# Norms 1 and 2 turned by VectorE blocks and DRAM transfers; items spread over five slots

**Profiler page.** One profiled execution on the slowest core, in us unless ns is written; L12 is line 12 of the kernel. 1 busy time (PEld: TensorE's weight loads), 2 busy tenths in 40 slices (PEclk: granted clock), 3 DMA queues, 4 the chain that ended last, 5 costly groups with the idle time before them and its releaser, 6 DMA issues.

```text
span 652.7 us, 13026 instructions
## 1 busy us (share of the span) xinstructions
PE 629.9 (97%) x4598; PEld 568.5 (87%) x4598; DVE 530.0 (81%) x1495; ACT 400.8 (61%) x693; POOL 297.9 (46%) x279
## 2 busy tenths in 40 slices
PE   8788989999999999999999999999999999999996
PEld 8677879889889899898898899899899988889885
DVE  6767989878978879879878878788888788988576
ACT  2746647557657566576566576576675665675563
POOL 4442367678433233333223423322432475786643
PEclk9979999999999999999999999999999999999999
DMA  8920000000102002022002021001020010000003
GB/s 288 313 110 2 1 22 30 25 24 30 54 1 66 1 2 66 2 66 65 1 0 57 7 64 48 17 2 39 27 66 17 1 30 20 18 26 21 21 2 130
DMA packets 29175, 29.03 MB, mean 44 GB/s; under 512 B 3265, under 2 KB 24769, under 8 KB 29122
## 3 DMA queue, kind: packets, MB, share of 16 engines
q1 hardware_dynamic: 26640, 24.12, 11.7%
q0 software_dynamic: 2048, 4.20, 2.2%
q10 hardware_dynamic: 434, 0.02, 0.1%
HBM read 17.85 MB, written 10.49 MB: 43 GB/s over the span
## 4 chain that ended last, share of the span: by engine, by line
PE 86%; DVE 6%; ACT 3%; POOL 2%; issue 1%; DMA 1%; DVEq 0%; ACTq 0%
PE psY L440 25%; PE psT L347 12%; PE psH L352 7%; PE psH L353 6%; PE psH L354 6%; PE psM L537 6%; PE psM L486 6%; PE psT L481 6%; PE psS L512 5%; DVE st L717 1%; PE psS L411 1%; DVE hid L976 1%; PE psS L520 1%; DVE qsum L1079 1%; PE psS L525 1%
## 5 line engine op out<-in xcount | busy, mean ns | idle before, releaser
L440 PEld LDWEIGHTS psY<-w_all,hid 128*128 128x128 f32 x1536 | 195.5, 191 | 18.6 <-issue 8.0
L440 PE MATMUL psY<-w_all,hid 128*128 128x128 f32 (+1 forms) x1536 | 203.4, 276 | 0.2 <-DVE X L948 0.2
L1166 POOL TENSOR_TENSOR rstd<-veps,minus_half 128x8 f32<-128x8 f32 x52 | 85.9, 1652 | 181.0 <-DVE veps L734 180.9
L976 DVE TENSOR_TENSOR hid<-psH,hsl 128x512 f32<-128x512 f32 x192 | 131.1, 684 | 33.7 <-ACT hsl L629 30.9
L629 ACT ACTIVATE hsl<-psH 128x512 f32<-128x512 f32 x192 | 114.3, 596 | 53.0 <-PE psH L354 50.4
L647 ACT ACTIVATE xh<-X,shift,rstd 128x128 f32<-128x128 f32 x280 | 116.9, 487 | 0.4 <-POOL shift L1169 0.3
L1220 POOL TENSOR_TENSOR xn_lo<-xn,xn_hi 128x512 fp32r<-128x512 f32 x46 | 57.8, 1278 | 101.3 <-DVE xn_hi L985 101.3
L352 PE MATMUL psH<-xn_hi,w_hi 128*128 128x512 f32 x184 | 86.1, 468 | 4.1 <-POOL xn_lo L1220 1.6
L717 DVE BATCH_NORM_STATS2 st<-X 128x6 f32<-128x128 f32 x384 | 80.6, 278 | 0.1
L353 PE MATMUL psH<-xn_hi,w_lo 128*128 128x512 f32 x184 | 72.9, 396 | 0.0
L354 PE MATMUL psH<-xn_lo,w_hi 128*128 128x512 f32 x184 | 72.5, 394 | 0.0
(11 more groups left out here) (153 smaller groups left out, 1048.3 us busy)
## 6 DMA issues: line engine op xcount, KB each, us to landing
wb<-expert_rows SPq DMA_DIRECT2D x40, 128.0 KB, 2.1
w_all<-in_w_dram SPq DMA_DIRECT2D x12, 256.0 KB, 4.8
sorted_x<-zeros SPq DMA_DIRECT2D x5, 512.0 KB, 6.4
xs<-sorted_x SPq DMA_DIRECT2D x10, 256.0 KB, 2.9
sorted_y<-ys SPq DMA_DIRECT2D x10, 256.0 KB, 2.4
xraw<-in_x_dram SPq DMA_DIRECT2D x4, 512.0 KB, 5.9
out_dram<-xraw SPq DMA_DIRECT2D x3, 512.0 KB, 2.6
expert_rows<-expert_all SPq DMA_DIRECT2D x1, 1024.0 KB, 8.1
```

The costliest lines, as they stand in the source:

```text
L440: last = nc.tensor.matmul(tile(psY, t), tile(hid[:, i % NC, :], t), of_layer(w2_all, l, c * D, D), start=(c == 0 and t == 0), stop=(c == N ...
L976: nc.vector.tensor_tensor(hid[:, i % NC, :], psH[:, i % 2, :], hsl[:, i % 2, :], ALU.max) \
L1166: nc.gpsimd.tensor_tensor(rstd[:, norm, :], veps[:, norm, :], minus_half[:, :], ALU.pow) \
```

**Old kernel.**

| | before |
|---|---|
| median of the timed runs | 653.16 us |
| the profiled execution | 654.56 us, span 652.7 us |
| busy over the span: TensorE / VectorE / ScalarE / GpSimd | 629.9 / 530.0 / 400.8 / 297.9 us |
| busy in the 100 us from 300 to 400: the same four | 99.97 / 82.36 / 62.97 / 33.71 us |
| granted TensorE clock, 300 to 400 us | 1.00 |
| busy share of the DMA engines, 300 to 400 us | 0.11 |
| chain that ended last, by engine | TensorE 86%, VectorE 6%, ScalarE 3%, GpSimd 2% |

**Task.**

```python
# x: 4 batches of 1024 tokens of 128 features, float32; 6 layers, 8 heads, hidden size 512
x = layernorm(x)                                    # input, no weights
for i in range(6):
    xn = layernorm(x, ln1_w[i], ln1_b[i])           # norm 1
    q, k, v = xn @ wq[i], xn @ wk[i], xn @ wv[i]
    q = softmax(q, axis=feature); k = softmax(k, axis=token)
    x = (q @ (k.T @ v per head)) @ wo[i] + bo[i] + x
    xn = layernorm(x, ln2_w[i], ln2_b[i])           # norm 2
    h = xn @ w1[i]; h = where(h >= 0, h, 0.01 * h)
    x = h @ w2[i] + x
# beside it: a router and 8 experts on the normalised input, g = silu(...); out = x_raw + s * g
```

**Modification.** Norm 1 (all but that of item 0) and norm 2 (all but that of the last item) are no longer turned by TensorE. VectorE transposes the matrix in blocks of 32x32 within its partitions' quadrants, one DMA writes the 128x1024 result to DRAM, four DMAs read it back, each into one quadrant of 32 partitions, and ScalarE writes it out, as before, in the order of tokens. An item now spans five slots, from s = n to s = n + 4: norm 1 in the first; keys, queries and softmaxes in the second; the attention's last matmul and norm 2 in the third; the feed-forward part in the fourth; its last four output chunks in the fifth. Every engine has a new order. ScalarE now normalises all eight tiles of norm 1 (VectorE did four of them) and makes the high part of norm 2 (VectorE did). The scaled copies of `wk` and `wv` and the per-layer bias matmuls are replaced by direct use of the weights and by bias work done once, in slot 1. The loop over layers is unrolled in full.

```diff
+        def by_block(a):
+            return a.rearrange("p (t i d) -> p i t d", i=NQ, d=Q)     # NQ = 4, Q = 32
+        def by_tile(a):
+            return a.rearrange("p (j t x) -> p t j x", j=NQ, x=Q)
...
+            def quadrants(dst, through, name):                         # SyncE
+                for i in range(NQ):
+                    sp.dma_start(dst[i * Q:(i + 1) * Q, :].rearrange("d (j x) -> d j x", j=NQ),
+                                 through.rearrange("(j d) (i x) -> i d j x", j=NQ, i=NQ)[i]).then_inc(sig(name), 16)
+            def feature_major1(n):
+                if there(n) and n > 0:
+                    sp.wait_ge(sig("blocks1_ready"), n)
+                    wait(sp, "turned1_ready", 16 * NQ * (n - 1))
+                    sp.dma_start(through1, blocks1[:, :]).then_inc(sig("through1_ready"), 16)
+                    sp.wait_ge(sig("through1_ready"), 16 * n)
+                    wait(sp, "xnT_ready", n)
+                    quadrants(turned1, through1, "turned1_ready")
+            def slot(s):
+                groups(s)
+                feature_major2(s - 2)
+                feature_major1(s)
...
-                if norm2 and attn:                                     # TensorE
-                    norm2_transposes(n, attn)
...
-                if norm1_next(l, j):
...
-                    transposes(psT, xh1[:, (j + 1) % 2, :]).then_inc(sig("t1_done"), 1)
...
+            def slot(s):
+                attention(s - 2)
...
+                output(s - 4, 4)
+                if group_of(s) is not None:
+                    turn_rows(group_of(s))
+                output(s - 4, 5, 6, 7)
+                hidden(s - 3, 0, 1)
+                if group_of(s) is not None:
+                    apply_expert(group_of(s))
+                keys(s - 1)
+                queries(s - 1)
...
+                hidden(s - 3, 2, 3)
+                keys_by_token(s - 1)
...
+                output(s - 3, 0, 1)
+                last_norm2_by_feature(s - 2)
+                key_sums(s - 1)
...
+                output(s - 3, 2)
+                hidden(s - 3, 4)
+                context(s - 1)
+                hidden(s - 3, 5)
+                output(s - 3, 3)
+                mixing(s - 1)
+                queries_by_feature(s - 1)
...
+                hidden(s - 3, 6, 7)
...
+            def attention_input(n):                                    # ScalarE
...
+                        act.wait_ge(sig("turned1_ready"), 16 * NQ * n)
+                        nc.scalar.activation(natural(xnT[:, :]), by_tile(turned1[:, :]), ACT.Identity,
+                                             bias=param(1, n), scale=param(0, n)).then_inc(sig("xnT_ready"), 1)
...
+            def slot(s):
+                slope(s - 4, 6, 7)
+                hidden_input(s - 3)
...
+                attention_input(s - 1)
...
+                slope(s - 3, 0, 1)
+                norm2(s - 2, 0)
+                norm2(s - 2, 1)
+                norm2(s - 2, 2)
+                exp_keys(s - 1)
+                slope(s - 3, 2)
+                norm2(s - 2, 3)
+                slope(s - 3, 3)
...
+                keys_by_token(s - 1)
...
+                exp_queries(s - 1)
+                norm1(s, 0)
+                norm1(s, 1)
+                norm1(s, 2)
+                norm1(s, 3)
...
+                slope(s - 3, 4, 5)
+                queries_by_feature(s - 1)
...
+            def blocks_of_norm1(n):                                    # VectorE
...
+                    nc.vector.transpose(blocks1[:, :], by_block(xh1[:, n % 2, :])).then_inc(sig("blocks1_ready"), 1)
...
+            def slot(s):
+                add_y(s - 4, 0)
+                leaky(s - 4, 6, 7)
...
+                add_attention(s - 2)
...
+                statistics2(s - 2)
...
+                add_y(s - 4, 1)
...
+                statistics1(s, 0)
+                statistics1(s, 1)
+                leaky(s - 3, 0, 1)
...
+                key_maxima(s - 1)
+                variances1(s)
+                query_maxima(s - 1)
...
+                blocks_of_norm2(s - 2)
+                leaky(s - 3, 2, 3)
...
+                query_sums(s - 1)
+                scale_key_sums(s - 1)
...
+                sum_reciprocals(s - 1)
+                mask_context(s - 1)
+                blocks_of_norm1(s)
+                leaky(s - 3, 4, 5)
...
+                finish_mix(s - 1)
...
+            def slot(s):                                               # GpSimd
...
+                low_part(s - 3, 0)
+                deviations2(s - 2)
+                low_part(s - 3, 1)
+                deviations1(s)
...
+                scale_queries(s - 1)
```

More of the change, by code:

```diff
@@ L199, in wait, with there, parts @@
             eng.wait_ge(sig(name), value)
[L201 to L209, removed]
+        ITEMS = NBATCH * L
+        def there(n):
+            return 0 <= n < ITEMS
+        def parts(n):
+            return xn2_hi[:, n % 2, :], xn2_lo[:, n % 2, :]
         def tile(a, t):
@@ L220, in xb, with param, natural, slots @@
         def xb(a, b, lo=0, n=T):
[L222 to L268, removed]
+            return a[:, b, lo:lo + n]
+        def param(k, n):
+            return lnp[:, k, n // NBATCH:n // NBATCH + 1]
+        def by_block(a):
+            return a.rearrange("p (t i d) -> p i t d", i=NQ, d=Q)
+        def by_tile(a):
+            return a.rearrange("p (j t x) -> p t j x", j=NQ, x=Q)
+        def natural(a):
+            return a.rearrange("p (t j x) -> p t j x", j=NQ, x=Q)
+        def slots(slot):
+            for s in range(1, ITEMS + 4):
+                slot(s)
         block = ctx.enter_context(nc.Block())
@@ L308, in rows_of, with load_group, groups @@
             def rows_of(a, g):
[L309 to L315, removed]
+                return a.rearrange("(g s p) d -> p g s d", s=GROUP, p=P)[:, g, :, :]
+            def load_group(g):
+                sp.dma_start(xs[:, :, :], rows_of(sorted_x, g)).then_inc(sig("sorted_loaded"), 16)
+                for k in range(GROUP):
+                    e = sp.value_load(tile_expert[0:1, g * GROUP + k:g * GROUP + k + 1], min_val=0, max_val=E - 1)
+                    sp.dma_start(wb[:, k, :], expert_rows[bass.ds(e, 1), :, :].rearrange("a p c -> p (a c)")) \
+                        .then_inc(sig("sorted_loaded"), 16)
+            def groups(s):
+                g = group_of(s)
                 if g is not None:
@@ L318, in slot @@
                     sp.dma_start(rows_of(sorted_y, g), ys[:, :, :]).then_inc(sig("sorted_rows_out"), 16)
-                g = turned_in(l, j)
+                g = group_of(s + 1)
                 if g is not None:
[L321 to L325, removed]
@@ new lines, in feature_major1, with feature_major2 @@
+            def feature_major1(n):
[6 more added lines that the diff above has]
+                    quadrants(turned1, through1, "turned1_ready")
+            def feature_major2(n):
+                if there(n) and n < ITEMS - 1:
+                    sp.wait_ge(sig("blocks2_ready"), n + 1)
+                    wait(sp, "turned2_ready", 16 * NQ * n)
+                    sp.dma_start(through2, blocks2).then_inc(sig("through2_ready"), 16)
+                    sp.wait_ge(sig("through2_ready"), 16 * (n + 1))
+                    wait(sp, "xn2_ready", n)
+                    quadrants(turned2, through2, "turned2_ready")
@@ L431, in w2_step @@
[L431 to L442, removed]
-                    last.then_inc(sig("y_done"), 1)
@@ new lines, in value_bias, with output_bias @@
+            def value_bias():
+                pe.wait_ge(sig("attn_loaded"), 16 * 4 * (L - 1))
+                pe.wait_ge(sig("first_loaded"), 16 * 4)
+                pe.wait_ge(sig("param_loaded"), 16 * 2)
+                for l in range(L):
+                    last = nc.tensor.matmul(psY[:, l:l + 1], wv_all[:, l, :], lnp[:, 1, l:l + 1], start=True, stop=True)
+                last.then_inc(sig("bv_done"), 1)
+            def output_bias(part, layers):
+                pe.wait_ge(sig("bv_ready"), 1)
+                wait(pe, "bias_ready", part)
+                for k, l in enumerate(layers):
+                    nc.tensor.matmul(tile(psY, k), bvm[:, l, :], wo_all[:, l, :], start=True, stop=False)
+                    last = nc.tensor.matmul(tile(psY, k), eighths[0:1, :], bo_row[:, l, :], start=False, stop=True)
+                last.then_inc(sig("bias_done"), 1)
@@ new lines, in hidden @@
+            def hidden(n, *chunks):
+                if not there(n):
+                    return
+                for i in chunks:
+                    half, c = i // NC, i % NC
+                    if n == 0 and i < 2:
+                        pe.wait_ge(sig("xn0T_ready"), NBATCH)
+                    if i == 0 and n % NBATCH == 0:
+                        pe.wait_ge(sig("w1_staged"), n // NBATCH + 1)
+                    if c == 0:
+                        pe.wait_ge(sig("xn2_lo_ready"), 2 * n + half + 1)
+                    wait(pe, "hid_ready", NF * n + i - 1)
```

(261 more changed lines are left out.)

539 lines of the change are left out of this document (177 added, 362 removed).

**Predicted.** The prediction took TensorE to bound the kernel where the change acts. From 653 us it took 42 for turnings, added 12 for waits and 3 for start and end, giving 626 us, range 602 to 660.

**Outcome.** The kernel now needs 2.7% less time.

The kernel after takes 635.83 us (median of four runs, 634.32 to 636.8). The ratio to the kernel before, run beside it, is 0.973, with a 95% interval from 0.969 to 0.977: faster by 17 us.

What follows compares the result with a forecast made beforehand.

Steps and rivals of the forecast that it cites:

- TensorE bounds the full slot: Steady part, 300 to 400 us: TensorE busy 99.97 us at the full granted clock, VectorE 82 and ScalarE 63.
- 42 us from 24 items at 1.76 us each: TensorE: two turnings fewer per item, 0.88 us each, about 42 us saved on the path that sets the end.
- The slot length of 24.14 us: Distance between two turnings of the keys in the kernel before; a full slot would then be 22.4 us.
- VectorE stays near 20 us per slot, ScalarE goes to 18: Per slot: VectorE loses 2.4 us, gains about as much, and fits with less slack; ScalarE rises from 15 to about 18.
- The trip through DRAM just holds, half a microsecond of waiting per slot, 12 us: Norm 1's input of the keys arrives just before TensorE needs it at 29.4 us; some waits add 12 us.
- as forecast: Norm 1: adding, statistics, normalising and the block transposition end near 21 us by the new orders.
- 28 to 29 forecast: Input of the keys there at 28 to 29 us, before TensorE comes to the keys at 29.4 us.
- Some 3 us at the start and the end: Start and end of the kernel: the deeper pipeline adds some us, 3 in the sum.
- 6 to 7 were forecast: Norm 1's DRAM trip: the write and then four reads take 6 to 7 us by estimate.
- The other way that was named: DRAM trip late, TensorE waits 3 us every slot: 30 us more, 683 us; chance of slower by over 0.3%, 0.20.

**Why the prediction was right, and where its sum was off.**

The prediction was 626 us, faster, with a range of 602 to 660; measured were 635.83 us. The main cause of the outcome is the one that it named: TensorE bounds the full slot, and the change takes two turnings of a 128x1024 matrix off it. A slot, the time from one item's key sums (the matmuls of `expkT` with `xh1`) to the next item's, became 1.8 us shorter. Putting one of the two turnings, that of norm 1, back on TensorE made the slot 0.82 us longer and the kernel 11 us slower (647.11 us), though VectorE then had less to do. VectorE's share did not stop the gain, though it went from 82% to 90%. That the total came within 10 us of the forecast is in part luck, as the terms show: a gain from the bias work that the sum does not have stands against a loss at the start that it put far too low.

Its terms, one by one:

- **42 us from 24 items at 1.76 us each.** The size per slot was right; the change takes away 46 turnings and not 48, as item 0's norm 1 and the last item's norm 2 stay. In the 20 slots between the key sums of item 3 and of item 23 the kernel is 38.9 us shorter. Of this 35 us are the turnings (20 x 1.76). By estimate some 6.5 us more are the bias work of five layers, which moved out of these slots: in the kernel before five of the slots held it and took 25.2 to 25.4 us, where one with neither bias nor expert work took 23.92. The waits for the trip through DRAM take 6.5 us away, and the remaining 4 us are not accounted for one by one. The slot length of 24.14 us was no usual one: the stretch it was read from holds no expert work and next to none of the bias work, and 15 of the 20 slots hold one of them and took 25.2 to 25.5 us. The difference did not suffer.
- **VectorE stays near 20 us per slot, ScalarE goes to 18.** With 90.36 and 79.51 us busy in 100 us and slots of 23.40 us they are at 21 and 19 us. One pass of the block transposition takes 1,234 ns for 128x1024, against 1,219 for a plain addition of that size.
- **The trip through DRAM just holds, half a microsecond of waiting per slot, 12 us.** It just holds. In the slot that is shown below, counted as in the kernel's own order from the last matmul of the attention at 290.48, the block transposition ends 20.9 us into the slot (310.18 + 1.24 - 290.48), as forecast; the input of the keys is ready at 30.5 us, a little later than the 28 to 29 forecast, and TensorE comes to the keys at 31.5 us. In the shorter slots without expert work it is often too late: TensorE waits 6.5 us in all, in ten of the 20 slots, eight of them without expert work. That is two thirds of the 10 us that the term has for 20 slots.
- **Some 3 us at the start and the end.** This is the step that failed. The start lost 16.9 us and the end 4.5. The start here is the time until the key sums of item 3, the end that from the key sums of item 23. The prediction put its 3 us down to a deeper pipeline and passed over two things: that the bias work of all six layers moves into slot 1, most of it ahead of the first key sums, and that TensorE would be granted a lower clock in slots 1 to 3 (0.66 from 30 to 60 us, where the kernel before had 0.89). With the bias work of layers 1 to 5 left out the kernel took 630.89 us and item 3's key sums began 7.9 us earlier. So moving this work cost the start about what it freed in the slots. With the idle places of slots 1 to 3 filled with transposes that nothing uses, and all bias work in place, the kernel took 632.02 us, not clear of the uncertainty by itself; with both, 625.04 us, with 11.8 of the 16.9 us back. The other 5 us of the start are open. At the end TensorE is idle for 10.7 us, where it was idle for 6.8 us before; why is open too.

The trip in one slot of the kernel after, from its timeline (start us, us, engine, line, operation):

```profile
290.48 1.99 PE L519 MATMUL psT<-mix,qsmT 128*128 128x128 f32 x16
...
310.18 1.24 DVE L1043 STREAM_TRANSPOSE blocks<-xh 128x1024 f32<-128x1024 f32 x1
...
311.44 0.34 SPq L311 DMA_DIRECT2D through<-blocks  x1
...
315.20 1.73 SPq L303 DMA_DIRECT2D turned<-through  x4
...
319.74 1.25 ACT L675 ACTIVATE xnT<-turned,lnp 128x1024 f32<-128x1024 f32 x1 [1.91 <-DMA turned<-through]
...
322.00 1.88 PE L460 MATMUL psT<-xnT,wk_all 128*128 128x512 f32 x4
```

The trip takes 8.3 us from the issue of the write to ScalarE's start (311.44 to 319.74), where 6 to 7 were forecast: the reads are issued 3.8 us after the write, and the last of the four, issued up to 1.7 us later, lands before 319.74. Between the end of ScalarE's pass, 320.99, and the keys, 322.00, there is 1.0 us to spare.

The other way that was named, that TensorE waits 3 us for the trip in every slot, did not come: the longest single wait in the 20 slots is 1.2 us.

The Trainium skill, "VectorE: DVE Perf Modes", section on the three transpose paths and the rules behind it, says that VectorE transposes only independent blocks of 32x32, and that a 128x128 transpose belongs on TensorE where its result may lie in PSUM. The result could lie in PSUM here, and this kernel is faster for leaving TensorE all the same, by 11 us for one norm: here TensorE was the engine without any time to spare, busy for 99.97 of 100 us.

**What to carry to other kernels.**

Where one engine is full in the steady part, moving work from it to engines and queues with room can pay by the work's own length in each slot, even if the detour takes many times as long, as long as the detour fits into a slot. Here 0.82 us of TensorE per slot were bought for norm 1 with a trip of 8.3 us; in ten of 20 slots the trip came late, and those waits took back 6.5 of 16.4 us. Judge the start and the end of a pipeline by themselves: work that is "done once, early" stands alone in front there. In this kernel the bias work of five layers cost the start 7.9 us, and had cost some 6.5 us spread over the layers. Dividing the span at the same instruction of the same items in both traces, first item, full part, last item, shows in three numbers where a gain went.

**What the runs showed of the hardware that had not been expected.**

The granted clock fell where TensorE looked busy. From 30 to 60 us it was busy for 27.55 us of 30 and was granted 0.66 of its clock on the mean, after single waits of 2.13, 0.99 and 1.73 us; a transposition of eight tiles then took 1.97 us and not 1.04. The kernel before had waits of 2.13 and 1.72 us in the same stretch and was granted 1.00 until 35 us, so the waits alone don't tell when the clock falls. Transposes that nothing uses, put into the idle places, raised it to 0.77, and to 0.94 together with the shorter bias work. The Trainium skill, "TensorE: Matmul & The Clock Gate", section on oscillation, says that TensorE falls to half its clock after idling and that a kernel can go back and forth so; the two levels show in this trace, where the granted clock was 0.50 from 45 to 50 us and 1.00 in the full part, but no run here shows idling as the sole cause.

The block transposition read its source in a strided order (32 elements at a time out of each tile of 128), and its 1,234 ns for 128x1024 elements are within 2% of the 1,219 ns of a plain addition of that size. By this comparison the order cost little; no transposition in plain order was run beside it.
